# Local attention: scores from 64-row products in two banks, one copy for queries and keys, norms through a logarithm on ScalarE, and a new order

**Trace summary.** One profiled execution on the slowest core, in us unless ns is written; L12 is line 12 of the kernel. 1 busy time (PEld: TensorE's weight loads), 2 busy tenths in 40 slices (PEclk: granted clock), 3 DMA queues, 4 the chain that ended last, 5 costly groups with the idle time before them and its releaser, 6 DMA issues.

```text
span 291.4 us, 4438 instructions; the slowest of 8 cores (286.8 to 291.4 us)
## 1 busy us (share of the span) xinstructions
PE 254.9 (87%) x1425; PEld 172.0 (59%) x1425; DVE 193.0 (66%) x520; ACT 156.8 (54%) x414; POOL 101.9 (35%) x143
## 2 busy tenths in 40 slices
PE   5996899898897788989889988988898988998895
PEld 2483365796464445765467636863586556664683
DVE  1556992224822489747985599649975798569863
ACT  2341893334422158634983488527863588248841
POOL 3047000000201079205940297008900593039500
PEclk9799997999977999999999999999999999999999
DMA  7999999103700000000000900072004500000000
GB/s 166 190 325 347 281 291 290 45 0 105 261 0 0 0 2 2 1 2 0 0 2 7 358 0 2 0 241 127 0 0 153 213 0 3 0 0 3 0 2 10
DMA packets 3623, 24.98 MB, mean 86 GB/s; under 512 B 656, under 2 KB 1296, under 8 KB 2192
## 3 DMA queue, kind: packets, MB, share of 16 engines
q1 hardware_dynamic: 3456, 24.44, 26.8%
q10 hardware_dynamic: 144, 0.26, 0.3%
HBM read 24.63 MB, written 0.07 MB: 85 GB/s over the span
## 4 chain that ended last, share of the span: by engine, by line
PE 41%; DVE 29%; issue 16%; POOL 6%; ACT 4%; DMA 1%; POOLq 0%; DVEq 0%
DVE diff_own_keys L1748 5%; PE banks L158 5%; PE banks L1474 4%; DVE diff_own_keys L1765 4%; PE banks L1574 3%; PE banks L1508 3%; PE banks L919 3%; DVE diff_own_keys L1756 3%; DVE diff_own_keys L1754 3%; PE banks L929 2%; DVE k_norm L1774 2%; DVE ssq L1732 2%; PE banks L1397 2%; PE banks L1492 2%; PE banks L1438 2%
## 5 line engine op out<-in xcount | busy, mean ns | idle before, releaser
L194 POOL TENSOR_TENSOR ln_rstd<-ln_var_eps,minus_half 128x1 f32<-128x1 f32 x12 | 6.6, 548 | 125.2 <-DVE ln_var_eps L190 125.2
L1651 ACT ACTIVATE prob<-banks,exp_bias,rn 128x128 f32<-128x128 f32 x96 | 36.1, 458 | 3.4 <-DVE exp_bias L1790 3.0
L158 PE MATMUL banks<-band_bf,ident_bf 128*128 128x512 bf16 x132 | 37.7, 414 | 0.0
L1438 PE MATMUL banks<-own_kT,qT 128*128 128x256 f32 x96 | 26.8, 395 | 3.1 <-ACT qT L1632 2.7
L1367 POOL TENSOR_TENSOR rn<-ssq_floor,minus_half 128x4 f32<-128x4 f32 x24 | 29.0, 1209 | 0.5
L1358 POOL TENSOR_TENSOR rn<-ssq_floor,minus_half 128x4 f32<-128x4 f32 x24 | 24.9, 1038 | 2.0
L1474 PE MATMUL banks<-v,probT 128*128 128x65 f32 x192 | 24.5, 271 | 0.8 <-ACT probT L1659 0.8
L1474 PEld LDWEIGHTS banks<-v,probT 128*128 128x128 f32 x192 | 23.8, 192 | 2.3 <-issue 1.9
L1438 PEld LDWEIGHTS banks<-own_kT,qT 128*128 128x128 f32 x96 | 16.3, 189 | 13.7 <-ACT qT L1632 8.2
L1341 POOL TENSOR_SCALAR ssq_floor<-ssq 128x8 f32<-128x8 f32 (+1 forms) x30 | 8.1, 270 | 37.2 <-DVE ssq L1737 34.8
L158 PEld LDWEIGHTS banks<-band_bf,ident_bf 128*128 128x128 bf16 x132 | 14.1, 109 | 11.4 <-issue 4.1
(11 more groups left out here) (253 smaller groups left out, 549.0 us busy)
## 6 DMA issues: line engine op xcount, KB each, us to landing
w_local<-in_w_local SPq DMA_DIRECT2D x4, 2585.5 KB, 22.3
moe_weights_in_out<-in_w_local SPq DMA_DIRECT2D x2, 2585.5 KB, 11.6
moe_weights_in_out<-in_moe_w SPq DMA_DIRECT2D x4, 1024.0 KB, 17.2
layer_vectors<-in_layer_vectors SPq DMA_DIRECT2D x1, 1152.0 KB, 23.8
w_taylor<-in_w_taylor SPq DMA_DIRECT2D x2, 512.0 KB, 8.1
w_cross<-in_w_cross SPq DMA_DIRECT2D x1, 514.0 KB, 24.2
w_diff<-in_w_diff SPq DMA_DIRECT2D x1, 384.0 KB, 7.1
vectors<-in_vectors SPq DMA_DIRECT2D x1, 324.5 KB, 10.8
```

The source lines that it names most:

```text
L158: self.nc.tensor.matmul(self.bank[bank][:, :], self.identb[:, :], self.maskb[:, :], start=True, stop=True)
L1438: last = nc.tensor.matmul(self.scores[k][:, h * S:(h + 2) * S], self.qT[g % 2][:, c, :], self.kz[g % 2][:, c, :, :], start=False, stop=(h ...
L1651: last = nc.scalar.activation(core.prob[g][:, h * S:(h + 1) * S], self.scores[k][:, j * S:(j + 1) * S], ACT.Exp, bias=self.nb[k % 2][:, j: ...
```

**Old kernel.**

- median of 3 runs: 294.15 us (293.37 to 307.23)
- span of the profiled execution, slowest core: 291.4 us
- spans of the 8 cores: 286.8 to 291.4 us
- mean granted TensorE clock of the cores: 0.977 to 0.999
- busy share of the span: PE 87%, PEld 59%, DVE 66%, ACT 54%, POOL 35%
- chain that ended last, by engine: PE 41%, DVE 29%, issue 16%, POOL 6%, ACT 4%

**Reference program.**

```python
def attn_layer(x, Wqkv, qs, ksc, Wo):
    q, k, v = (sh(t) for t in jnp.split(x @ Wqkv, 3, -1))
    q = l2norm(q) * qs          # t / max(norm(t), 1e-12), by head
    k = l2norm(k) * ksc
    q = q * cos * scale + rotate_half(q) * sin * scale
    k = k * cos * inv + rotate_half(k) * sin * inv
    out = local_attention(q, k, v)   # softmax(q k^T * 8 under a band mask) @ v
    return out.transpose(0, 2, 1, 3).reshape(b, n, INNER) @ Wo

for i in range(DEPTH):
    x = attn_layer(shift_tokens(x), Wqkv[i], q_scale[i], k_scale[i], Wo[i]) + x
    x = ffn_layer(shift_tokens(x), ln_g[i], ln_b[i], W1[i], b1[i], W2[i], b2[i]) + x
```

**Modification.** The scores of a part of four heads now lie in two banks, the even heads in one and the odd ones in the other, and each head has its own product over 64 rows; the zero-padded key tile is gone. Queries and keys of a group are turned into one bank and copied out at once. The inverse norm is exp(-0.5 ln(s)) on ScalarE, with the floor on VectorE; GpSimd adds the rotated terms of queries and keys and multiplies the keys by their norm. ScalarE copies all of the turned output, and table sets are loaded by an instruction of their own. All engines' lists have a new order.

```diff
-    def load_act_table(self, function):
...
+    def load_act_set(self, name):
+
+        self.nc.scalar.preload_act_table_set(name)
...
-    P_BY_DVE, P_BY_ACT = (1, 2), (0, 3, 4)
+    P_BY_DVE, P_BY_ACT = (0, 1), (2, 3, 4)
...
-        self.sq, self.t1, self.t2, self.sm = ([work[:, 2 * k + i] for i in range(2)] for k in range(4))
+        self.sq, self.t1 = [work[:, i] for i in range(NG)], [work[:, NG + i] for i in range(2)]
+        self.t2 = [work[:, NG + 2 + i] for i in range(2)]
+        self.sm = [core.sb(f"qk_rotated{i}", [P, 2 * G, HD_F]) for i in range(2)]
         self.kn = [core.sb(f"k_norm{i}", [P, G, HD_F]) for i in range(2)]
-        self.ssq, self.ssc = ([core.sb(f"{n}{i}", [P, 2 * G]) for i in range(2)] for n in ("ssq", "ssq_floor"))
+        self.ssq, self.ssc, self.ln_ssq = ([core.sb(f"{n}{i}", [P, 2 * G]) for i in range(NG)]
+                                           for n in ("ssq", "ssq_floor", "ssq_log"))
         self.rn = [core.sb(f"rn{i}", [P, 2 * G]) for i in range(NG)]
 
-        self.qT = [core.sb(f"qT{i}", [P, 2, S]) for i in range(2)]
-        self.kz = [core.sb(f"own_kT{i}", [P, 2, 2, S]) for i in range(2)]
+        self.qkT = [core.sb(f"qkT{i}", [P, 2, 2, S]) for i in range(2)]
...
-        self.turned_q, self.turned_k = bank[7], bank[0]
...
+        self.turned_qk = bank[7]
+        self.probT_bank = [bank[3], bank[4]]
+
+        self.scores = [core.banks[:, first:first + 2, :] for first in (5, 1, 5, 1, 5)]
+        self.out = [bank[0], bank[0], bank[7], bank[0], bank[5]]
+        self.ybank = [bank[1], bank[2]]
+        self.o, self.fs, self.down, self.next_xT = bank[4], bank[6], bank[6], bank[3]
...
-        def floor(heads, i, m):
...
+        def sum_queries(n, g):
+            i = g % 2
+            pool.wait_ge(self.t_ready, n + 1)
+            if g >= 2:
+                pool.wait_ge(self.qk_turned, n - 1)
+            nc.gpsimd.tensor_tensor(self.sm[i][:, 0:G, :], self.t1[i][:, 0:G, :], self.t2[i][:, 0:G, :],
+                                    ALU.add).then_inc(self.smq_ready, 1)
+
+        def sum_keys(n, g):
+            i = g % 2
+            pool.wait_ge(self.t_ready, n + 1)
+            if g >= 2:
+                pool.wait_ge(self.kn_ready, n - 1)
+            nc.gpsimd.tensor_tensor(self.sm[i][:, G:, :], self.t1[i][:, G:, :], self.t2[i][:, G:, :],
+                                    ALU.add).then_inc(self.smk_ready, 1)
+
+        def keys_by_norm(n, g):
+            i = g % 2
+            pool.wait_ge(self.smk_ready, n + 1)
+            pool.wait_ge(self.rn_ready, 2 * n + 2)
+            if g >= 2:
+                pool.wait_ge(self.qk_turned, n - 1)
+            nc.gpsimd.tensor_tensor(self.kn[i][:, :, :], self.sm[i][:, G:, :], along(self.rn[g][:, G:], HD_F),
+                                    ALU.mult).then_inc(self.kn_ready, 1)
 
         pool.wait_ge(core.lvec_in, 16)
         pool.wait_ge(core.tab_rest_in, 16)
         rotation(0)
         self.ln.pool_rstd(pool, LOCAL_IN - 1)
         for l in range(DEPTH):
-            for g in range(NG):
...
+            n0 = NG * l
+            sum_keys(n0, 0)
+            sum_queries(n0, 0)
+            keys_by_norm(n0, 0)
+            sum_keys(n0 + 1, 1)
+            sum_queries(n0 + 1, 1)
+            keys_by_norm(n0 + 1, 1)
+            sum_keys(n0 + 2, 2)
+            sum_queries(n0 + 2, 2)
+            keys_by_norm(n0 + 2, 2)
+            sum_queries(n0 + 3, 3)
+            sum_keys(n0 + 3, 3)
+            keys_by_norm(n0 + 3, 3)
...
-        def turn_q(g):
...
+        def turn_qk(g):
             if g >= 1:
-                pe.wait_ge(self.q_stored, n0 + g)
-            pe.wait_ge(self.sm_ready, n0 + g + 1)
-            sm = self.sm[g % 2][:, :, :].rearrange("p h e -> p (h e)")
-            for c in range(2):
-                last = nc.tensor.transpose(self.turned_q[:, c * S:(c + 1) * S], sm[:, c * P:(c + 1) * P], ident)
-            last.then_inc(self.q_turned, 1)
-
-        def turn_k(g):
-            if g >= 1:
-                pe.wait_ge(self.k_stored, n0 + g)
+                pe.wait_ge(self.qk_stored, n0 + g)
+            pe.wait_ge(self.smq_ready, n0 + g + 1)
             pe.wait_ge(self.kn_ready, n0 + g + 1)
...
+            for i, of in enumerate((self.sm[g % 2][:, 0:G, :], self.kn[g % 2][:, :, :])):
+                for c in range(2):
+                    last = nc.tensor.transpose(self.turned_qk[:, (2 * i + c) * S:(2 * i + c + 1) * S],
+                                               of[:, 2 * c:2 * c + 2, :].rearrange("p h e -> p (h e)"), ident)
+            last.then_inc(self.qk_turned, 1)
 
         def scores(k):
             first, n = self.PARTS[k]
             g = first // G
-            if k < 2:
-                pe.wait_ge(self.v_stored, 2 * l + k + 1)
-            elif k < 4:
+            if k == 0:
+                pe.wait_ge(self.v_stored, 2 * l + 2)
+            elif k == 1:
+                pe.wait_ge(self.t_ready, n0 + 2)
+            else:
+
                 pe.wait_ge(self.exp_ready, p0 + k - 1)
-            else:
-
-                pe.wait_ge(self.y_ready, p0 + 1)
-            nc.tensor.matmul(self.scores[k][:, 0:n * S], core.identb[:, :], core.maskb[:, 0:n * S], start=True,
-                             stop=False)
-            pe.wait_ge(self.q_stored, n0 + g + 1)
-            pe.wait_ge(self.k_stored, n0 + g + 1)
-            for h in range(0, n, 2):
-                c = (first + h) % G // 2
-                last = nc.tensor.matmul(self.scores[k][:, h * S:(h + 2) * S], self.qT[g % 2][:, c, :],
-                                        self.kz[g % 2][:, c, :, :], start=False, stop=(h + 2 == n))
+            for j in range(2):
+                nc.tensor.matmul(self.scores[k][:, j, 0:n * S // 2], core.identb[:, :], core.maskb[:, 0:n * S // 2],
+                                 start=True, stop=False)
+            pe.wait_ge(self.qk_stored, n0 + g + 1)
+            for c in range(n // 2):
+                at = first % G // 2 + c
+                for j in range(2):
+                    rows = slice(j * HD_F, (j + 1) * HD_F)
+                    last = nc.tensor.matmul(self.scores[k][:, j, c * S:(c + 1) * S], self.qkT[g % 2][rows, 0, at, :],
+                                            self.qkT[g % 2][rows, 1, at, :], start=False, stop=(c + 1 == n // 2))
             last.then_inc(self.scores_ready, 1)
...
-        def output(*chunks):
...
         project_first(1)
...
         project(self.piece_bank[1], 1, self.qk_proj)
         project(self.vbank[0], NG, self.v_proj)
         project(self.piece_bank[2], 2, self.qk_proj)
-        turn_q(0)
-        turn_k(0)
+        project(self.piece_bank[3], 3, self.qk_proj)
         if l > 0:
 
             pe.wait_ge(self.x_summed, 2 * l)
         project(self.vbank[1], NG + 1, self.v_proj)
+        turn_qk(0)
         scores(0)
-        turn_q(1)
-        turn_k(1)
-        project(self.piece_bank[3], 3, self.qk_proj)
+        turn_qk(1)
         scores(1)
+        turn_qk(2)
         turn_p(0)
-        turn_q(2)
-        turn_k(2)
+        scores(2)
+        turn_qk(3)
         values(0)
-        scores(2)
-        turn_k(3)
-        turn_q(3)
+        scores(3)
         turn_p(1)
-        scores(3)
         scores(4)
+        turn_p(2)
         values(1)
-        turn_p(2)
         turn_p(3)
+        values(2)
+        turn_p(4)
         turn_y(0)
-        turn_p(4)
-        values(2)
         values(3)
-        output(0, 1)
+        turn_y(1)
         values(4)
-        turn_y(1)
+        output(0)
         turn_y(2)
-        output(2, 3)
         turn_y(3)
-        output(4, 5)
-        output(6)
-        output(7)
+        output(1)
+        output(2)
+        output(3)
         core.keep_clock(1, ATTN_DUM)
...
+        def inverse_norm(g):
+            n = n0 + g
+            act.wait_ge(self.ssc_ready, n + 1)
+            nc.scalar.activation(self.ln_ssq[g][:, :], self.ssc[g][:, :], ACT.Ln).then_inc(self.rn_ready, 1)
+            act.wait_ge(self.rn_ready, 2 * n + 1)
+            nc.scalar.activation(self.rn[g][:, :], self.ln_ssq[g][:, :], ACT.Exp, scale=-0.5).then_inc(self.rn_ready, 1)
...
-        def store_q(g):
...
+        def store_qk(g):
+            act.wait_ge(self.qk_turned, n0 + g + 1)
             if g >= 2:
                 act.wait_ge(self.scores_ready, p0 + g - 1)
-            nc.scalar.copy(self.qT[g % 2][:, :, :], self.turned_q[:, 0:2 * S]).then_inc(self.q_stored, 1)
...
+            nc.scalar.copy(self.qkT[g % 2][:, :, :, :], self.turned_qk[:, :]).then_inc(self.qk_stored, 1)
...
         square_first(1)
         square_first(0)
         square(1)
+        core.load_act_set(LOG_EXP_SET)
+        inverse_norm(0)
+        square(2)
         store_v(0)
-        store_q(0)
-        store_k(0)
-        if l > 0:
-            core.load_act_table(ACT.Exp)
-        square(2)
         store_v(1)
-        store_q(1)
-        store_k(1)
+        store_qk(0)
+        inverse_norm(1)
+        square(3)
+        inverse_norm(2)
+        store_qk(1)
```

(128 more changed lines are left out.)

41 lines of the change are left out of this document (1 added, 40 removed).

**Outcome.** Change in run time: -4.2%.

The changed kernel takes 282.27 us (median of 4 runs), the kernel before 294.43 us (median of 4); the ratio is 0.958, with a 95% interval of 0.953 to 0.964. In some executions, whatever the kernel, the cores of one die or of both ran at a lower granted clock (0.81 through whole layers in the traces), so the times of the experiments are those of executions without it, and the experiments are compared by the length of one layer at a granted clock of 1.00.

What follows compares the result with a forecast made beforehand. The prediction took VectorE and its list's order to bound the local attention stages. Cutting each from 24.9 to 21.5 us, 3 us a layer less unseen waits, gave 17 us over six layers: 277 us, range 269 to 288.

Steps and rivals of the forecast that it cites:

- VectorE bound the stage: Local attention stage: VectorE, busy 20.9 of 24.9 us, and its list's order bind; the change takes off 4.8 us a layer.
- ScalarE sets the pace afterwards: Local attention stage after the change: ScalarE, at about 19 us, becomes the pacing engine, with VectorE at about 16 us.
- Half-height products change little: Score products over 64 rows, and the joined turns, change little because TensorE waits for the other engines; no size given.
- The first scores about 1 us later: Start of a layer: first group's keys pass floor, logarithm, exponential and three GpSimd steps, delaying first scores about 1 us.
- The attention stage at 21.5 us: Local attention stage falls from 24.9 to 21.5 us, booked as 3 us a layer less some unseen waits.
- The four floors, put at 0.2 us each: Four floor operations added to VectorE's list in each layer, estimated at 0.2 us each.
- The other side: GpSimd's three steps and ScalarE's longer list delay every group's scores 1 us: about 293 us; within 2% had chance 0.10.

**Why the prediction was right in direction and range, and 5 us too hopeful.**

The forecast was 277 us, within 269 to 288; the kernel took 282.3 us against 294.4 before.

**The main cause.** The change relieves two engines of the local layers' attention at once: VectorE of the key sums and key products, ScalarE of split copies. One layer went from 31.33 to 29.27 us, 2.06 us in each of six. With only the key terms put back on VectorE, in the better of two places in its list, a layer at full clock took 31.64 us (the kernel 317 to 332 us, as TensorE's clock fell in other layers); with only the joined copy split in three again a layer took 31.19 us (the kernel 298.4 us). So each relief without the other is worth next to nothing, and the 12 us need both. Whether the two are enough without the new order of the lists and the norm on ScalarE wasn't tried.

**VectorE bound the stage: right, but half of the story.** VectorE's work in a layer fell from 24.27 to 20.56 us, and its part of the chain of waits in a layer's attention from 13.2 us to 8.0. With the key terms back on VectorE, ScalarE waited 0.99 and 1.47 us for VectorE ahead of two exponentials. The prediction named this as what the change brings, and booked ScalarE's copies only as a balance against its new work. Splitting that copy again, 0.37 and twice 0.37 us in place of 0.58, lengthened a layer by 1.92 us: in ScalarE's list the next group's norm waits behind the copies.

**ScalarE sets the pace afterwards: right for a part of the stage.** From the first exponentials to the third ones' end, 5.8 us, exponentials and joined copies follow one another on the chain with hardly a gap, 0.58 us of copy and 1.5 us of exponentials a group. Ahead of them VectorE still holds the chain for 8.0 us, and behind them TensorE does. In the attention stage VectorE was busy for 17.2 us, not about 16, and ScalarE for 17.8, not about 19.

**Half-height products change little: right.** With products of 128 rows as well as split copies a layer took 31.22 us, with split copies alone 31.19 us. Beside the joined copy the longer products weren't tried.

**The first scores about 1 us later: right, though little of it reached ScalarE.** The first score products began 7.12 us after the layer's first projection, 5.87 us before the change. The first exponentials began only 0.33 us later, 9.59 against 9.26 us: the products themselves took 0.71 in place of 1.10 us, and from the start of the first maximum to the exponentials it was 1.05 us in place of 1.67, as VectorE's list no longer has a sum of squares between that maximum and the bias.

**The attention stage at 21.5 us: this step failed, and it is the term that was mis-sized.** It measured 22.9 us, so 2.0 us a layer and not 3. Up to the third exponentials 2.5 us had been won; the rest of the layer, which the prediction let follow ScalarE's list while "TensorE waits for the others", gave 0.5 us back. From the third exponentials to the sum into x it was 8.20 us before and 8.68 us after. There TensorE was busy for 7.40 of the last 7.40 us, and ScalarE for only 5.12. That TensorE's amount of work isn't the bound alone either was shown by cutting its value products from 4.1 to 2.7 us a layer, with each odd head given its even neighbour's probabilities: the layer lost 0.32 us, and TensorE then started 0.14 us behind ScalarE's copies and exponentials. Transposes, copies, value products, divisions and output products depend on one another across three engines, and the relief of VectorE did not shorten them. Putting the last exponentials ahead of one copy there made a layer 0.68 us longer.

**The four floors, put at 0.2 us each, took 0.36 us on average**, 0.68 us the first of a layer, and that one is on the chain of waits, so it is part of the delay at the start.

**The other side** (GpSimd's three steps a group at 0.8 to 0.95 us make every group later) didn't come: its sums took 0.73 us and its products 0.61 us.

**What to carry to other kernels.**

When a change relieves two engines that are close to each other in a stage (20.9 and 18.2 us of 24.9 here), undo each relief alone before crediting one: here a layer was back at 31.64 and 31.19 us, from 29.27. Price the end of a stage apart from its middle, by who is busy there; here 2.5 us won in the middle left the steps at the end at 8.7 us, and 8.2 before. Put a small operation that another engine's in-order list waits for early: with the key terms on VectorE and ScalarE waiting 2.3 us for a floor of eight columns the kernel took 337 us, with that floor earlier 317 to 332, both with drops of TensorE's clock.

**What the runs showed of the hardware that was not expected.**

**Behind a late copy TensorE's clock was halved for 12 us.** With the key terms on VectorE and the fourth floor late, TensorE was busy 0.95, 1.24 and 0.35 us in three successive stretches of 2 us, and stood 2.29 us at their end for a copy of ScalarE's; in the last the granted clock fell from 1.00 (2.4 GHz) to 0.50 (1.2 GHz), and it came back only after 12 us of products without a gap. Both cores looked at had mean clocks of 0.74 to 0.82 in every whole layer, the eight cores' mean clocks were 0.835 to 0.869, these layers took 37.3 us and more, and the kernel 337.3 us. With the floor earlier the drop came in some layers only. The Trainium skill, "TensorE: Matmul & The Clock Gate", What's actually happening, says that the default state is throttled and activity releases the throttle; the trace agrees on the fall after little work, 1.00 to 0.50. A relief that leaves TensorE with less to do may bring a kernel nearer to this. With ScalarE's copies split, the layer that keeps the full clock is as long whether the score products are short or long (31.19 and 31.22 us). But in the profiled execution with the short ones the clock fell to 0.50 on every core at some time between 115 and 275 us, and with the long ones it was never under 0.81 there. The kernel with the short ones ran at mean clocks of 0.95 to 0.97 and took 298.4 us, the one with the long ones at 0.98 to 1.00 and 292.3 us.

**A tiny VectorE operation ends with GpSimd's.** The changed kernel's floors of 128x8 in the timeline view, and GpSimd beside them:

```profile
193.04 0.68 DVE L1725 TENSOR_SCALAR ssq_floor<-ssq 128x8 f32<-128x8 f32 x1
...
194.24 0.16 DVE L1725 TENSOR_SCALAR ssq_floor<-ssq 128x8 f32<-128x8 f32 x1
```

```profile
192.98 0.72 POOL L1344 TENSOR_TENSOR qk_rotated<-diff_own_keys 128x256 f32<-128x256 f32 x1
194.35 0.61 POOL L1361 TENSOR_TENSOR k_norm<-qk_rotated,rn 128x256 f32<-128x256 f32 x1 [0.66 <-ACT rn L1621]
```

The first ran beside GpSimd's addition and ended with it, at 193.72 against 193.70 us; the second began in a gap of GpSimd and took 0.16 us. The other two of the layer also began beside a GpSimd addition and ended within 0.03 us of it, after 0.41 and 0.20 us. The Trainium skill, "GPSIMD Engine Reference", Specifications, has the two engines share their SBUF interfaces, with contention for VectorE operations in a 2-port mode or with two SBUF inputs; the trace agrees that a VectorE operation can be held up beside GpSimd's, 0.68 against 0.16 us. Whether this floor, which has one SBUF input, ran in such a mode isn't shown.
